# A depthwise convolution on TensorE: from 64 by 64 squares to sixteen 32 by 32 squares, in a decoder layer

## The edit

The squares become 32 by 32. A call still handles four blocks, now in four banks, one to a bank; for block `b` of a call the four row groups go to column groups turned by `b`, so that the sixteen squares of a call lie on different parts of the array and different banks. Each block's turn is undone by the rows in which the down weights are loaded, in seven pieces; the up weights and the taps keep their order. One silu covers the four banks. All calls use banks 0 to 3. The lists of all engines are written anew; waits that an earlier call of the list had already made are dropped. `BY_PEAKS` is empty, so `hidden_peaks`, `token_max` and `peaks_transpose` are never called.

```diff
-    UP_STEPS, DOWN_STEPS = 5, 3
+    SIDE = 4
+    BY_PEAKS = ()
+    UP_STEPS, DOWN_STEPS = 3, 3
...
-            sp.dma_start(w_raw[:, KD * F:2 * KD * F].rearrange("p (f n) -> p f n", f=NF),
-                         w_down.rearrange("(f p) n -> p f n", p=P)).then_inc(raw_loaded[1], 16)
+            for b in range(SIDE):
+                for a, e in ((0, P - b * ROWS), (P - b * ROWS, P)):
+                    if a < e:
+                        to = (a + b * ROWS) % P
+                        sp.dma_start(w_raw[to:to + e - a, KD * F:2 * KD * F]
+                                     .rearrange("p (f n) -> p f n", f=NF)[:, b::SIDE, :],
+                                     w_down.rearrange("(f p) n -> p f n", p=P)[a:e, b::SIDE, :]).then_inc(raw_loaded[1], 16)
...
-            def silu(w, c, b, bank):
+            def silu(w, c, bank):
...
-                fs = bank_blocks(w, c, b)
-                act.activation(act_out[:, fs[0]:fs[-1] + 1:2, a:e], bank_view(bank, w, c, b),
-                               ACT.Silu).then_inc(silu_ready, 1)
+                act.activation(act_out[:, SIDE * c:SIDE * (c + 1), a:e],
+                               psum[:, bank:bank + SIDE, 0:e - a], ACT.Silu).then_inc(silu_ready, 1)
...
             def floor_up():
-                src = w_part.rearrange("p (k g e h c) -> p k g e h c", k=KD, e=2, h=2, c=Q)
-                dst = w_up_q[:, :, :].rearrange("p k (g e h c) -> p k g e h c", e=2, h=2, c=Q)
                 dve.wait_ge(quantise_up, 2)
-                dve.tensor_scalar(dst[:, :, :, 0, :, :].rearrange("p k g h c -> p (k g) (h c)"),
-                                  src[:, :, :, 0, :, :].rearrange("p k g h c -> p (k g) (h c)"),
-                                  -1.0, None, ALU.max).then_inc(quantise_up, 1)
-                for h in range(2):
-                    dve.tensor_scalar(dst[:, :, :, 1, 1 - h, :].rearrange("p k g c -> p (k g) c"),
-                                      src[:, :, :, 1, h, :].rearrange("p k g c -> p (k g) c"),
-                                      -1.0, None, ALU.max).then_inc(quantise_up, 1)
+                dve.tensor_scalar(w_up_q[:, :, :].rearrange("p k n -> p (k n)"), w_part, -1.0, None,
+                                  ALU.max).then_inc(quantise_up, 1)
...
-            def convolve(w, c, banks, *after):
+            def convolve(w, c, bank, *after):
...
+                for b in range(SIDE):
+                    for row in range(0, P, ROWS):
+                        col = (row + b * ROWS) % P
+                        pe.matmul(psum[col:col + ROWS, bank + b, 0:e - a], cb_rows[row:row + ROWS, row:row + ROWS],
+                                  picker[row:row + ROWS, SIDE * c + b, 0:e - a],
+                                  start=True, stop=False, skip_group_check=True)
+                for tap in range(3):
+                    for b in range(SIDE):
+                        for row in range(0, P, ROWS):
+                            col = (row + b * ROWS) % P
+                            ins = pe.matmul(psum[col:col + ROWS, bank + b, 0:e - a],
+                                            diags[row:row + ROWS, SIDE * c + b, tap, :],
+                                            hs[row:row + ROWS, SIDE * c + b, a + tap:e + tap],
+                                            start=False, stop=(tap == 2), skip_group_check=True)
...
             pe.wait_ge(consts_ready, 2)
             keep_warm(11, 0, ones)
             norm1_transpose(0, 4)
-            keep_warm(3, 1, ones)
-            project(0, 0, 4, (xn1T_ready, 1))
-            project(1, 0, 5)
-            keep_warm(4, 1, ones)
...
+            keep_warm(2, 4, ones, (xn1T_ready, 1))
+            project(0, 0, 4)
+            norm1_transpose(1, 5)
+            project(1, 0, 6)
+            project(1, 1, 5)
...
-            weights_total(0, 7, (k_ready, 3))
-            project(1, 3, 5, (xn1T_ready, 4))
-            values_of(0, 7, (mean_ready[0], 1))
...
+            scores(3, 1, (squared, 16))
+            weights_total(0, 6)
+            context_up(0, 1, 4, (gated, 1))
...
+            convolve(0, 0, 0)
+            ffn_up(0, 1, 5, (xqT_ready, 2))
+            ffn_up(1, 0, 4)
+            context_down(3, 0, 6)
+            ffn_up(1, 1, 5, (hs_ready, 2))
+            convolve(0, 1, 0, (silu_ready, 1))
+            xqT_transpose(2, 4)
+            context_down(3, 1, 6)
+            convolve(1, 0, 0, (silu_ready, 2))
+            ffn_up(2, 0, 6, (x2_ready, 4))
+            ffn_up(2, 1, 4)
+            convolve(1, 1, 0, (silu_ready, 3))
+            hidden_rows(0, 0, 5)
+            convolve(2, 0, 0, (silu_ready, 4))
+            hidden_rows(0, 1, 4, (hs_ready, 6))
+            xqT_transpose(3, 6)
+            convolve(2, 1, 0, (silu_ready, 5))
+            hidden_rows(1, 0, 5, (token_max_ready, 1))
+            ffn_up(3, 0, 6)
+            hidden_rows(1, 1, 4, (token_max_ready, 2))
+            spread_hidden_scales(0, 0)
+            ffn_up(3, 1, 5, (token_max_ready, 3))
+            convolve(3, 0, 0, (s2B_ready, 1))
+            keep_warm(4, 5, ones, (hs_ready, 8))
+            spread_hidden_scales(1, 5)
+            convolve(3, 1, 0, (silu_ready, 7))
+            ffn_down(0, 0, 5, (s2B_ready, 2))
+            hidden_rows(2, 0, 4)
+            hidden_rows(2, 1, 0)
+            hidden_rows(3, 0, 1)
+            hidden_rows(3, 1, 2)
+            ffn_down(0, 1, 5)
+            ffn_down(1, 0, 4)
+            keep_warm(3, 2, ones, (token_max_ready, 8))
+            spread_hidden_scales(2, 2)
+            ffn_down(1, 1, 4)
+            spread_hidden_scales(3, 5)
+            keep_warm(7, 5, ones, (s2B_ready, 4))
+            ffn_down(2, 0, 5)
             ffn_down(2, 1, 5)
...
```

More of the change, by code:

```diff
@@ L179, in decoder_layer @@
         SUMS = [(t, j) for t in range(T) for j in range(t + 1)]
-        CONVOLVED = [(w, c) for w in range(T) for c in range(len(CALLS[w]))]
-        SILUS = [(w, c, b) for w, c in CONVOLVED for b in range(2)]
+        MAXIMA = [(t, h) for t in range(T) for h in range(2) if h or t not in BY_PEAKS]
+        BY_ROWS = [(t, h) for t, h in MAXIMA if t not in BY_PEAKS]
         UPS = [(t, u) for t in range(T) for u in range(UP_PARTS[t])]
@@ L270, in mask @@
                                    pattern=[[0, 2 * KD * PAIR], [1, P]], channel_multiplier=-1).then_inc(masked, 1)
-            def build_ident64():
-                pool.tensor_tensor(ident64[:, :], ident[:, 0:Q], ident[:, Q:P], ALU.add).then_inc(eye64_ready, 1)
             def tap_diagonals(f):
                 if f == 0:
[L278 to L282, removed]
+                    pool.wait_ge(conv_loaded, 32)
+                    pool.wait_ge(eye32_ready, 1)
+                pool.tensor_tensor(diags[:, f, :, :], ident32[:, :].unsqueeze(1).to_broadcast([P, 3, ROWS]),
+                                   cw[:, f, :].unsqueeze(2).to_broadcast([P, 3, ROWS]),
                                    ALU.mult).then_inc(diag_ready, 1)
@@ L334, in _ @@
             heads_outside_dims(0, 0)
+            rstd(0, 1)
             heads_outside_dims(1, 1)
+            rstd(0, 2)
             cast_identity()
-            build_ident64()
+            rstd(0, 3)
             eps_group(1)
+            mask(0, 0)
             eps_group(2)
[L340 to L343, removed]
             mask(0, 1)
+            mask(1, 0)
+            mask(1, 1)
             tap_diagonals(0)
             tap_diagonals(1)
+            mask(2, 0)
+            split_bias()
             tap_diagonals(2)
+            rstd(1, 0)
+            mask(2, 1)
+            mask(3, 0)
             tap_diagonals(3)
-            mask(1, 0)
-            mask(1, 1)
+            mask(3, 1)
             tap_diagonals(4)
+            rstd(1, 1)
+            rstd(1, 2)
+            rstd(1, 3)
+            rstd(2, 0)
+            rstd(2, 1)
             tap_diagonals(5)
             tap_diagonals(6)
+            rstd(2, 2)
             tap_diagonals(7)
[L355 to L366, removed]
             rstd(2, 3)
@@ L475, in _ @@
             heads_outside_dims(0, 1)
+            xn1T_copy(0, 4)
             heads_outside_dims(1, 0)
[L477 to L480, removed]
+            xn1T_copy(1, 5)
+            k_copy(0, 6)
+            k_copy(1, 5)
             square(0, 0, 0)
             square(0, 0, 1)
-            k_copy(1, 6)
-            xn1T_copy(3, 5)
-            k_copy(2, 7)
+            xn1T_copy(2, 5)
             square(1, 1, 0)
             square(1, 1, 1)
-            k_copy(3, 5)
-            v_copy(0, 7)
-            v_copy(1, 6)
+            xn1T_copy(3, 5)
+            k_copy(2, 6)
+            v_copy(0, 4)
             square(1, 0, 0)
             square(1, 0, 1)
-            sum_weights(1)
+            v_copy(1, 7)
             square(2, 2, 0)
@@ L499, in _ @@
             square(2, 0, 1)
[L500 to L503, removed]
+            k_copy(3, 4)
+            onT_copy(0, 5)
             square(2, 1, 0)
             square(2, 1, 1)
+            onT_copy(1, 4)
             square(3, 3, 0)
```

(278 more changed lines are left out.)

215 lines of the change are left out of this document (47 added, 168 removed).

## The program it belongs to

```python
# x: (8, 512, 256); L0_ffn_w1: (1024, 256); conv_w: (1024, 1, 3); w2: (256, 1024)
x = x + linear_attention(layernorm(x), Wq, Wk, Wv, Wo)      # 16 heads of 16, causal, squared scores
n = layernorm(x)
x = x + (gelu(n @ ctx.T) * (n @ ctx.T)) @ ctx               # ctx: (512, 256) of its own batch element
n = layernorm(x)
h = bit_linear(n, w1)                                       # rows rounded to 8 bits, weights to -1, 0, 1
h = depthwise_conv1d(h, conv_w, conv_b)                     # 3 taps along the tokens, 1024 channels
h = silu(h)
x = x + bit_linear(h, w2)                                   # needs max |h| of each token first
```

## Where the time went without the edit

| | before |
|---|---|
| time, median of 3 | 103.36 us (101.11 to 103.49) |
| profiled execution, its own time | 100.86 us |
| its span (slowest of 8 cores) | 99.0 us |
| PE busy | 92.4 us (93%), 1373 products |
| PE weight loads | 78.7 us (79%) |
| DVE busy | 58.4 us (59%) |
| ACT busy | 49.4 us (50%) |
| POOL busy | 28.1 us (28%) |
| chain that ended last | PE 73%, DMA 11%, DVE 8% |
| granted TensorE clock | 1.00 (0.999 to 1.000 on all cores) |

### Its profile

One profiled execution on the slowest core, in us unless ns is written; L12 is line 12 of the kernel. 1 busy time (PEld: TensorE's weight loads), 2 busy tenths in 40 slices (PEclk: granted clock), 3 DMA queues, 4 the chain that ended last, 5 costly groups with the idle time before them and its releaser, 6 DMA issues.

```text
span 99.0 us, 3275 instructions; the slowest of 8 cores (98.1 to 99.0 us)
## 1 busy us (share of the span) xinstructions
PE 92.4 (93%) x1373; PEld 78.7 (79%) x1373; DVE 58.4 (59%) x152; ACT 49.4 (50%) x93; POOL 28.1 (28%) x61
## 2 busy tenths in 40 slices
PE   5967997999999999999999999999999999999970
PEld 5957986869878678797779889889899887899850
DVE  1333738595304073041497478984496959799981
ACT  2323375659987855788974633026956160320100
POOL 6648426089996022700250001220020000000000
PEclk9999999999999999999999999999999999999999
DMA  0899997910000000000000000000000000001102
GB/s 11 219 177 275 355 315 205 306 65 0 7 0 0 0 7 3 0 7 3 0 7 0 0 0 7 0 7 0 0 7 0 7 0 0 7 0 53 60 3 106
DMA packets 4799, 5.49 MB, mean 55 GB/s; under 512 B 688, under 2 KB 4272, under 8 KB 4784
## 3 DMA queue, kind: packets, MB, share of 16 engines
q1 hardware_dynamic: 4240, 4.75, 15.6%
q10 hardware_dynamic: 544, 0.52, 2.5%
HBM read 4.75 MB, written 0.52 MB: 53 GB/s over the span
## 4 chain that ended last, share of the span: by engine, by line
PE 73%; DMA 11%; DVE 8%; issue 3%; SPq 2%
PE psum L924 22%; DMA act_out<-w_up 11%; PE psum L1093 11%; PE psum L973 10%; PE psum L992 10%; PE psum L1037 7%; PE psum L1102 3%; DVE act_out L751 3%; PE psum L929 2%; PE psum L1001 2%; PE psum L1084 2%; PE psum L1117 2%; DVE mx L730 2%; DVE xn L764 1%; SPq L227 1%
## 5 line engine op out<-in xcount | busy, mean ns | idle before, releaser
L395 ACT ACTIVATE A<-psum 128x1024 f32<-128x1024 f32 x20 | 19.4, 1021 | 8.3 <-PE psum L973 8.3
L258 POOL TENSOR_TENSOR rs<-mv,neg_half 128x1 f32<-128x1 f32 x12 | 7.6, 634 | 33.8 <-DVE mv L593 33.7
L973 PE MATMUL psum<-qT,kT 32*128 32x256 f32 x160 | 11.5, 400 | 0.7 <-DVE qT L613 0.7
L1093 PE MATMUL psum<-hs,diags 64*64 64x128 f32 (+2 forms) x384 | 12.0, 269 | 0.0
L935 PE MATMUL psum<-ones 128*128 128x128 f32 x64 | 10.6, 328 | 1.2 <-POOL ones L320 1.2
L935 PEld LDWEIGHTS psum<-ones 128*128 128x128 f32 x64 | 9.9, 240 | 1.2 <-POOL ones L320 1.2
L1093 PEld LDWEIGHTS psum<-hs,diags 64*64 64x64 f32 x384 | 10.5, 133 | 0.0
L992 PE MATMUL psum<-A,V 128*32 128x128 f32 x320 | 10.2, 275 | 0.0
L269 POOL TENSOR_SCALAR_AFFINE_SELECT A<-A 128x1024 f32<-128x1024 f32 x8 | 8.6, 1099 | 5.4 <-ACT A L395 5.4
L992 PEld LDWEIGHTS psum<-A,V 128*32 128x32 f32 x320 | 8.3, 110 | 2.1 <-issue 2.0
L973 PEld LDWEIGHTS psum<-qT,kT 32*128 32x128 f32 x160 | 7.2, 184 | 2.9 <-issue 1.7
(11 more groups left out here) (110 smaller groups left out, 148.4 us busy)
## 6 DMA issues: line engine op xcount, KB each, us to landing
act_out<-w_up SPq DMA_DIRECT2D x1, 1024.0 KB, 11.3
act_out<-w_down SPq DMA_DIRECT2D x1, 1024.0 KB, 10.1
wqk_raw<-w_qk ACTq DMA_DIRECT2D x2, 256.0 KB, 5.7
ctxT<-ctx_cols SPq DMA_DIRECT2D x1, 512.0 KB, 9.9
ctxR<-ctx_rows SPq DMA_DIRECT2D x1, 512.0 KB, 12.2
out<-xn SPq DMA_DIRECT2D x4, 128.0 KB, 1.7
x_in<-x SPq DMA_DIRECT2D x2, 128.0 KB, 4.0
x_in<-x SPq DMA_DIRECT2D x1, 256.0 KB, 7.4
```

Of the source, the lines that this page charges most:

```text
L258: pool.tensor_tensor(rs[n][:, t:t + 1], mv[n][:, t, 1:2], neg_half[:, t:t + 1], ALU.pow).then_inc(rstd_ready[n], 1)
L395: act.activation(A[:, c % RING, 2 * h:2 * h + 2, :, :, :].rearrange("p r m e n -> p (r m e n)"), psum[:, 2 * h:2 * h + 2, :].rearrange("p ...
L973: ins = pe.matmul(psum[:, r, m * 2 * P:(m + 1) * 2 * P], kT[row:row + ROWS, j, m, :], qT[row:row + ROWS, t, m, :, :].rearrange("p e t -> p ...
L1093: ins = pe.matmul(bank_view(bank, w, c, b)[col:col + Q, n, :], diags[row:row + Q, f, tap, :], hs[row:row + Q, f, a + tap:e + tap], start=F ...
```

## Measured

The edit cost 11.5% of the run time.

The changed kernel takes 112.7 us (111.98 to 113.45, 4 runs) against 102.23 us of the kernel before on the same chip: 1.115 of the time before, 95% interval 1.101 to 1.128. Some executions of any kernel run a few per cent longer, at a lower clock on some cores: the medians in this text are of all executions, and the ratios leave those out (112.7 us against 101.1 us of before).

The account below looks back on a forecast made before the run. TensorE was taken to bound 72 to 88 us, VectorE the end. Terms 4 - 1 - 1 + 0.5 = 2.5 us off a profiled 100.86 us (median before 103.36, higher) led to 99.2 us, range 96.3 to 102.6.

Parts of the forecast that it names:

- Sixteen squares side by side: Convolution calls on TensorE: sixteen squares would bring 7 ns a record against 27 ns, 96 x 7 = 0.67 us.
- I take 9 ns: Pace assumed per record in a convolution call: 112 x 9 = 1.0 us a call against 1.5.
- the 4 us of gain: TensorE time saved in the stage it bounds, 72 to 88 us: 8 x 0.5 = 4 us.
- eight weight loads of the bias in 0.14 us: Evidence on feeding the squares: loads with their products started 17 ns each, called an upper bound.
- The prediction's way to the slower side: Records start at 15 ns or slower, 1.7 us a call; with shared-bank waits 105.5 us; slower by over 2%: 0.12.
- 0.5 to 1 us of stalls on the shared banks: All convolution calls use the same four banks, so each waits for the silu before it: 0.5 to 1 us.
- About 0.5 us for the new orders: At the start, the new orders drop some filling products, a gain of about 0.5 us.
- 1 us for VectorE filling up: Between 72 and 88 us, VectorE, 13.3 of 16 us busy, fills up as the stage shrinks, costing 1 us.

## Review

### Why the prediction was wrong

**The main cause.** 99.2 us were predicted and 112.7 us measured. Sixteen small squares took as long a call as the larger squares did before (1.53 us against 1.55), so there was no gain, and the supply of instructions made the loss. The change doubled the convolution's TensorE instructions (56 to 112 pairs of weight load and product a call), and they did not arrive in time: six stalls inside the runs of products, 9.1 us of TensorE, 256 TensorE instructions apart (to within one), each ended 1.3 to 1.6 us after a 16 KB packet of instructions had landed. With squares of 64 by 64 put back and all else as changed, the stalls were gone and the kernel took 99.81 us against 101.93 us of before. With the squares of before and only the tap products cut in two, the old kernel rose to 111.41 us, with 5.5 us of such stalls. Half the columns in each product, with as many instructions, left the changed kernel at 112.95 us. The count does not settle it alone: with squares of 64 by 64 in the new lists and the tap products cut in two, 104 pairs a call, the stalls were 1.6 us and the kernel took 104.38 us, where the same 104 pairs in the old lists had 5.5 us of them. Two things go with the long stalls of the changed kernel: 112 pairs pass in 1.53 us, and in four of six blocks of 256 the next packet started late (2.3 to 5.4 us after the block was reached, instead of 1.1), each time behind a wait for another engine early in the block. Thirty tiny, useless products early on, which moved the blocks by 60 pairs, took the stalls to 3.8 us and the time from 112.7 to 105.84 us. That the early wait itself delays the packet fits these cases and is not shown by itself.

**The clock.** After stalls of 1.0 and 2.2 us in short order the granted clock went from 1.00 to 0.50 for 6.8 us, and again for 3.4 us after two more. Sixteen transposes at 97 us took 3.34 us at that level, where eight took 0.88 us at full level in the kernel before (chain of waits, after and before):

```profile
97.16 3.34 PE psum L1098 x16
```
```profile
76.41 0.88 PE psum L1102 x8
```

So 1.6 us were lost there and, by like comparisons, about 2 us at 80 to 87 us, both estimates. Stalls of 9.1 us and 3.6 us of half clock are 12.7 us, against 12.4 us between the spans with the two sizes of squares (110.6 and 98.2 us). With the squares put back, and with the blocks shifted, where no stall was over 1.2 us, the clock was 0.994 to 1.000 on all cores. The drop came with the stalls and is not a second cause. The Trainium skill, "TensorE: Matmul & The Clock Gate", section "Why this matters for your kernels", warns that long idle gaps between bursts of products bring the clock back to half. The trace agrees in kind, with 2.78 of 5 us busy ahead of the 0.50; but its gaps were shorter than those of that row, 2.4 us at most, and the measurement decides.

**The prediction, point by point.**
- Sixteen squares side by side would bring 7 ns a record (one weight load and its product): as a part of the pace this was about right, as the whole not. Halving the columns took 3.4 ns off 13.7 ns, so the columns account for some 7 ns, an estimate, and as much again does not go with them. What that other part is stays open.
- "I take 9 ns", 1.0 us a call against 1.5, is the step of the sum that failed. It was 13.7 ns and 1.53 us, against 1.55 us before, so the 4 us of gain were nothing. No row stood under the 9 ns. The one that was weighed, eight weight loads of the bias in 0.14 us, holds the last load's own 0.10 us, so the eight started within 0.04 us: a short burst, which says nothing of 96 float records in a row. In the changed kernel sixteen such loads started within 0.05 us, and the taps behind them still ran at 13.7 ns (worked out from the traces). The prediction's way to the slower side, 15 ns or slower and 105.5 us, was nearer on the pace but had no stalls in it.
- The supply of instructions had no term at all, and it made the loss: 9.1 us of stalls and with them 3.6 us of half clock. The page before had it: 11 packets of 16 KB on the queue of instructions for 1373 products, and 224 instructions to be run in 1 us a call. The faster I took the squares to be, the sooner each packet would have been needed.
- 0.5 to 1 us of stalls on the shared banks: 0.3 us were measured, and 0.2 us with the squares put back, where no stall of the supply could hide them.
- About 0.5 us for the new orders: with the squares put back, orders, single silu and shared banks together gave 1.5% (0.7 to 2.2%). They were the good part of the change. What each gave was not tried apart.
- 1 us for VectorE filling up never came to bear, since the stage did not shrink; it was busy 57.2 us, against 58.4 us before.

**The supply and the pace.** The instructions moved in packets of 16 KB, one for 256 of them, and each packet started while the block before it ran. The Trainium skill, "Runtime: NRT & Kernel Launch", section "Instruction fetch mechanics", states that instructions come in 16 KiB blocks of 256, that the next is fetched while the present one runs, and that the crossing is mostly hidden. The trace agrees on the block and on the next one's fetch beside the present one; that it is hidden held at 27 ns a pair, not at 14 (9.1 us of stalls, and 3.8 us with the blocks shifted), and at 16 it hung on the lists (1.6 us in the new ones, 5.5 us in the old). On the pace, the Trainium skill, "TensorE: Matmul & The Clock Gate", section "Measured speedup vs the span model", gives about 4 ns for each further square; by it 112 records would cost some 0.45 us a call, an estimate. The measured 1.53 us decide: each record here also loads weights of its own.

### What to carry to other kernels

Count instructions as well as columns: when a change packs the array more tightly with smaller squares, work out how long 256 instructions last at the pace of the dense products (128 x 13.7 ns = 1.8 us here) and compare it with the 3.4 to 4.0 us in which a block came here at best. A stall inside a run of products that no semaphore ends, repeated at a fixed count of instructions, is the sign. Then either have fewer and larger products (this took all the stalls away here), or shift the blocks (this took 5 of the 9 us, and holds only until something ahead changes its number of instructions); slow products between the dense ones may help too, which was not tried. And time a change of orders and a change of tiling apart, as here one hid the other's gain.

### What was not expected of the hardware

- A block of 256 TensorE instructions came every 3.4 to 4.0 us at best and about 4.9 us where packets started late (7.8 us once); the packet itself took 0.9 to 1.4 us, and a stalled TensorE went on 1.3 to 1.6 us after it had landed.
- After a stall, the packet of the next block starts 1.0 to 1.6 us after TensorE reaches the present one; in the changed kernel's four late cases, with a wait for another engine early in the block, it started only after that wait. How far into the block the point lies up to which a wait does this was not tried; between 70 and 86 instructions would fit the changed kernel's six cases, an estimate. Why the packets of the shifted kernel started 1.4 to 1.6 us after the block in four cases, without such a wait, stays open.
- Squares of 32 by 32 with their own weights and 128 columns ran at 13.7 ns a record, with 64 columns at 10.4 ns; squares of 64 by 64 at 27.3 ns, and with 64 columns at 16.1 ns (1.55 us / 96, the first call of the run with the squares back and the taps halved). Cutting a product in two thus costs 18% on the array, before any stall. Split as above, squares of 64 have 22 ns that go with the columns and 5 ns that do not, squares of 32 have 7 and 7, an estimate: the small squares gain in the part of the columns alone, and pay the other part twice as often.
- Adding 30 tiny products to the engine that bounds the kernel made it 6% faster (112.7 to 105.84 us).
